# A four-layer graph network on one core: row numbers for the gathers read in place, and other places in device memory for its tables

### Which function is being tuned?

```python
x = _layernorm(x + gin(x))     # segment_sum(x[dst], src) + x, then W1 (256x512) + b1, W2 (512x256) + b2
x = _layernorm(x + gcn(x))     # twice: h = x @ W; segment_sum(h[src] * dinv[src] * dinv[dst], dst), self loops
                               # included; relu between the two
x = _layernorm(x + hop(x))     # x, A x and A A x side by side, @ W (768x256) + b; A x = segment_sum(weight * x[dst], src)
x = _layernorm(x + gat(x))     # xt = x @ W; alpha = softmax over 4 heads of leaky_relu(l[src] + r[dst]);
                               # out = sum over heads of alpha * xt[dst], repeated for each head
```

### Which lines change?

- GpSimd reads the row numbers from the whole table (`end`, `other`, `hop_index`, the ends of the edges) and no longer from a ring; VectorE's copies and the semaphore `indexed` are gone.
- GpSimd's gathers are written out for all 392 tiles of a phase and no longer in a loop. Except in the gat phase they wait for the use of older buffers by half groups (4 tiles).
- Counting of the sources: 21 groups are counted beside the first sort, and 28 in gin_e; it was 22 and 27. The end of the count comes after group 27 of gin_e.
- `sorted_src` has 4 NP elements where it had 2 NP (NP = 50,176, 4 bytes each), and a tensor that nothing uses stands between z1 and z2. It has 74 * 1024 elements of 4 bytes.
- In the preparation the row of zeros is sent after the first three of nine loads.

```diff
+HALF = 4
+GAP = 74 * 1024
...
-def copy_ahead(s, g, b, copies):
-    if isinstance(g, int):
-        for k in ((0, 1, 2) if g == 0 else (2,)):
-            if g + k < s.NG:
-                copies(g + k, (b + k) % R)
-    else:
-        copies(g + 2, (b + 2) % R)
...
-        self.part = self.s.NG - self.s.full
+        self.counted_beside = self.s.full // R * R + R
+        self.part = self.s.NG - self.counted_beside
...
 def edge_phase(...):
-                def body(g, b):
-                    if not first(g):
-                        e.wait_ge(summed, (g - R + 1) * G)
-                    e.wait_ge(indexed, g + 1)
-                    e.nop(nofuse=True)
-                    for t in range(G):
-                        gather(e, rows[b][:, t, :], table[:, :], index[b][:, t:t + 1]).then_inc(got[b][t // Q], 16)
-
-                run_groups(e, s, body)
+                for n in range(T):
+                    g, b, t = n // G, n // G % R, n % G
+                    if t % HALF == 0 and g >= R:
+                        e.wait_ge(summed, n - R * G + HALF)
+                        e.nop(nofuse=True)
+                    gather(e, rows[b][:, t, :], table[:, :], tabs["other"][:, n:n + 1]).then_inc(got[b][t // Q], 16)
...
-                def copies(g, b):
-                    if not first(g):
-                        wait_free(e, got, g, b)
-                    e.tensor_copy(index[b][:, :], cols(tabs["other"], g)).then_inc(indexed, 1)
-
                 def body(g, b, counting=False):
-                    copy_ahead(s, g, b, copies)
-                    if counts and isinstance(g, int) and g == s.full:
-                        counts.ends(e, prepare[4])
...
+                    if counts and isinstance(g, int) and g == counts.counted_beside - 1:
+                        counts.ends(e, prepare[4])
...
 def node_phase(...):          # hop_phase and gat_phase likewise
+                for n in range(T):
+                    g, b, t = n // G, n // G % R, n % G
+                    if t % HALF == 0 and g >= R:
+                        e.wait_ge(added if summed_in else summed, n - R * G + HALF)
+                        e.nop(nofuse=True)
+                    if g < R or present is None:
+                        ins = gather(e, A[b][:, t, :], runs[:, :], end[:, n:n + 1])
+                    else:
+                        ins = gather_present(e, A[b][:, t, :], runs[:, :], end[:, n:n + 1], s.NP)
+                    ins.then_inc(got[b][t // Q], 16)
...
 def gnn_stack(nc, a, out):
-        sorted_src, sorted_dst = dram("sorted_src", (2 * s.NP,)), dram("sorted_dst", (s.NP, 4))
-        z1, z2, x3 = (dram(n, (s.NP, D)) for n in ("z1", "z2", "x3"))
+        sorted_src, sorted_dst = dram("sorted_src", (4 * s.NP,)), dram("sorted_dst", (s.NP, 4))
+        z1 = dram("z1", (s.NP, D))
+        dram("gap", (GAP,))
+        z2, x3 = (dram(n, (s.NP, D)) for n in ("z2", "x3"))
```

More of the change, by code:

```diff
@@ L143, in wait_group @@
         wait_rows(e, got, g, b, t, per_tile)
-def wait_free(e, got, g, b, per_tile=1):
-    for q in range(G // Q):
-        e.wait_ge(got[b][q], (g - b) * (16 * Q * per_tile // R))
 def gather(e, out, table, index):
@@ L269, in _ @@
                             ).then_inc(loaded, 16)
-            e.wait_ge(zeroed, 1)
-            e.dma_start(runs[s.NP:s.NP + 1, :], c.zero_row[0:1, :]).then_inc(zero_put, 16)
+                if dst is edges["key"]:
+                    e.wait_ge(zeroed, 1)
+                    e.dma_start(runs[s.NP:s.NP + 1, :], c.zero_row[0:1, :]).then_inc(zero_put, 16)
+            e.wait_ge(loaded, 16 * 9)
             e.wait_ge(zero_put, 16)
-            e.wait_ge(loaded, 16 * 9)
 class Network:
@@ L1067, in edge_phase @@
         sem = semaphores(nc, ctx, f"{name}")
-        index = [sb(f"index{b}", [P, G], I32) for b in range(R)]
         flag = [sb(f"flag{b}", [P, G], F32) for b in range(R)]
@@ L1079, in edge_phase @@
             ctx.enter_context(nc.psum_tensor(f"{name}_run_ps{t}", [P, 512], F32)) for t in range(RUNS)]
-        indexed, flagged, summed, wrote = sem("indexed"), sem("flagged"), sem("summed"), sem("wrote")
+        flagged, summed, wrote = sem("flagged"), sem("summed"), sem("wrote")
         copied = sem("copied")
@@ L1167, in body @@
                 def body(g, b, counting=False):
+                    counting = counting or (counts and isinstance(g, int) and g < counts.counted_beside)
                     if counting:
@@ L1216, in body @@
                     def body(g, b, counting):
+                        counting = counting or (isinstance(g, int) and g < counts.counted_beside)
                         if prepare and isinstance(g, int) and g in (1, 3):
                             prepare[1][g // 2](e)
-                        if isinstance(g, int) and g == s.full:
-                            counts.bases(e, prepare[4])
                         for t in range(G):
                             if counting:
-                                counts.count_tile(e, g + counts.part, t, isinstance(g, int) and g == s.full - 1 and t == G - 1)
+                                counts.count_tile(e, g + counts.part, t, isinstance(g, int) and g == counts.counted_beside - 1 and t == G - 1)
                             beside.count_tile(e, g, t)
+                        if isinstance(g, int) and g == counts.counted_beside - 1:
+                            counts.bases(e, prepare[4])
                     run_groups(e, s, body, 1)
@@ L1257, in ring @@
             return [sb(f"{n}{b}", shape, dt) for b in range(k)]
-        index, flag, factor = ring("index", [P, G], I32), ring("flag", [P, G], F32), ring("factor", [P, G], F32)
+        flag, factor = ring("flag", [P, G], F32), ring("factor", [P, G], F32)
         rows, run, made = ring("rows", [P, G, W], F32), ring("run", [P, G, D], F32), ring("made", [P, G, WIDE], F32)
@@ L1270, in hop_phase @@
         weighed_ps = [ctx.enter_context(nc.psum_tensor(f"{name}_weighed_ps", [P, 512], F32)), carry_ps]
-        indexed, flagged, weight_set, weighed, summed, turned, copied, multiplied, kept, wrote = (
-            sem("indexed"), sem("flagged"), sem("weight_set"), sem("weighed"), sem("summed"), sem("turned"),
+        numbered, flagged, weight_set, weighed, summed, turned, copied, multiplied, kept, wrote = (
+            sem("numbered"), sem("flagged"), sem("weight_set"), sem("weighed"), sem("summed"), sem("turned"),
             sem("copied"), sem("multiplied"), sem("kept"), sem("wrote"))
@@ L1283, in _ @@
             def _(e):
[L1284 to L1292, removed]
+                for n in range(T):
+                    g, b, t = n // G, n // G % R, n % G
+                    if t % HALF == 0 and g >= R:
+                        e.wait_ge(summed, n - R * G + HALF)
+                        if first_hop:
+                            e.wait_ge(numbered, g - R + 1)
+                        e.nop(nofuse=True)
+                    gather(e, rows[b][:, t, :], table[:, :], index_of[:, n:n + 1]).then_inc(got[b][t // Q], 16)
                 e.wait_ge(fix_sum, 1)
@@ L1397, in _ @@
                 e.memset(run[R - 1][:, G - 1, :], 0.0).then_inc(flagged, 1)
[L1399 to L1402, removed]
                 def keep(g, b, t):
@@ L1427, in body @@
                             wait_group(e, got, g, b)
-                            e.tensor_copy(cols(next_index, g), rows[b][:, :, D])
+                            e.tensor_copy(cols(next_index, g), rows[b][:, :, D]).then_inc(numbered, 1)
                         e.wait_ge(weighed, g * G + (t + 1))
@@ L1514, in ring @@
             return [sb(f"{n}{b}", shape, dt) for b in range(k)]
-        index = ring("index", [P, G], I32)
         A, X, O = ring("A", [P, G, AW], F32), ring("X", [P, G, XW], F32), ring("O", [P, G, OW], F32)
@@ L1527, in node_phase @@
         out_ps = [ctx.enter_context(nc.psum_tensor(f"{name}_out_ps{b}", [P, 512], F32)) for b in range(RINGS)]
-        indexed, factored, added, turned, copied, multiplied, summed = (
-            sem("indexed"), sem("factored"), sem("added"), sem("turned"), sem("copied"), sem("multiplied"), sem("summed"))
+        factored, added, turned, copied, multiplied, summed = (
+            sem("factored"), sem("added"), sem("turned"), sem("copied"), sem("multiplied"), sem("summed"))
         halved, measured, chain, root_asked, root_done, factors, normed = (
@@ L1706, in _ @@
             def _(e):
[L1707 to L1710, removed]
                 def copy_factors(g, b):
@@ L2008, in ring @@
             return [sb(f"{n}{b}", shape, dt) for b in range(k)]
-        index = ring("index", [P, 2, G], I32)
         A, X, O = ring("A", [P, G, D], F32), ring("X", [P, G, D], F32), ring("O", [P, G, D], F32)
@@ L2024, in gat_phase @@
         out_ps = [ctx.enter_context(nc.psum_tensor(f"gat_out_ps{b}", [P, 512], F32)) for b in range(2)]
-        indexed, turned, copied, multiplied, kept = (sem("indexed"), sem("turned"), sem("copied"),
```

(9 more changed lines are left out.)

### What does the profiler show before the change?

One profiled execution on the slowest core, in us unless ns is written; L12 is line 12 of the kernel. 1 busy time (PEld: TensorE's weight loads), 2 busy tenths in 40 slices (PEclk: granted clock), 3 DMA queues, 4 the chain that ended last, 5 costly groups with the idle time before them and its releaser, 6 DMA issues. The chain is left out here.

```text
span 6096.0 us, 93486 instructions
## 1 busy us (share of the span) xinstructions
PE 3816.8 (63%) x17737; PEld 2756.1 (45%) x17737; DVE 4172.6 (68%) x12638; ACT 3399.2 (56%) x8743; POOL 4166.0 (68%) x4331
## 2 busy tenths in 40 slices
PE   5664499910038881003776779989989896666665
PEld 1110277710026660002544567767777774444443
DVE  9777689967752326786777766656667775777776
ACT  9783266632335553334766755556656674556555
POOL 0777577757777776777555557767767776777775
PEclk9655699955569995556998999999999998888787
DMA  0666599956679995667777778989989995555554
GB/s 7 199 199 212 178 300 296 296 191 206 207 232 290 291 291 185 207 206 240 271 256 263 263 259 317 319 290 316 318 287 294 314 315 171 157 163 154 159 162 131
DMA packets 387729, 1434.30 MB, mean 235 GB/s; under 512 B 100154, under 2 KB 156776, under 8 KB 281304
## 3 DMA queue, kind: packets, MB, share of 16 engines
q1 hardware_dynamic: 186120, 936.23, 42.1%
q0 software_dynamic: 201424, 496.26, 30.6%
HBM read 882.77 MB, written 570.26 MB: 238 GB/s over the span
## 5 line engine op out<-in xcount | busy, mean ns | idle before, releaser
L153 POOL DMA_INDIRECT gcn_e_rows<-z,gcn_e_index x784 | 757.9, 967 | 303.3 <-issue 223.0
L1345 PE MATMUL hop_e_out_ps<-w_hop,hop_e_hT 128*128 128x260 f32 x3136 | 831.8, 388 | 0.0
L1634 PE MATMUL gcn_n_out_ps<-w_gcn,gcn_n_hT 128*128 128x256 f32 x3136 | 827.7, 388 | 0.0
L1165 ACT ACTIVATE gcn_e_run<-gcn_e_run_ps 128x256 f32<-128x256 f32 x784 | 300.9, 384 | 717.5 <-DVE gcn_e_run_ps L1142 686.9
L1228 PE MATMUL gcn_e_carry<-gcn_e_run,dst_fix 128*128 128x256 f32 x4 | 2.4, 714 | 1026.3 <-ACT gcn_e_run L1165 1026.3
L153 POOL DMA_INDIRECT gin_e_rows<-in_x,gin_e_index x392 | 385.2, 983 | 278.1 <-DVE gin_e_index L1117 166.3
L1634 PEld LDWEIGHTS gcn_n_out_ps<-w_gcn,gcn_n_hT 128*128 128x128 f32 x3136 | 549.8, 196 | 44.5 <-DVE gcn_n_O L1752 0.2
L1345 PEld LDWEIGHTS hop_e_out_ps<-w_hop,hop_e_hT 128*128 128x128 f32 x3136 | 537.2, 191 | 67.6 <-ACT hop_e_hT L1377 12.1
L1683 ACT ACTIVATE gcn_n_hT<-gcn_n_hT_ps 128x256 f32<-128x256 f32 x784 | 300.9, 384 | 475.9 <-PE gcn_n_hT_ps L1621 475.8
L1142 DVE SCALAR_TENSOR_TENSOR gcn_e_run_ps<-gcn_e_run_ps,gcn_e_flag,gcn_e_rows 128x256 f32<-128x256 f32 x784 | 386.3, 493 | 245.6 <-DMA gcn_e_rows<-z,gcn_e_index 211.8
L159 POOL DMA_INDIRECT gcn_n_A<-runs,gcn_n_index x360 | 366.7, 1019 | 266.7 <-DVE gcn_n_index L1710 164.3
(11 more groups left out here) (379 smaller groups left out, 11418.2 us busy)
## 6 DMA issues: line engine op xcount, KB each, us to landing
gcn_n_X<-z SPq DMA_DIRECT2D x98, 1024.0 KB
runs<-gcn_e_run SPq DMA_DIRECT2D x96, 1024.0 KB
x<-gcn_n_O SPq DMA_DIRECT2D x49, 1040.0 KB
hop<-hop_e_made SPq DMA_DIRECT2D x49, 1040.0 KB
hop_e_first_made<-hop SPq DMA_DIRECT2D x49, 1040.0 KB
hops<-hop_e_made SPq DMA_DIRECT2D x49, 1040.0 KB
hop_n_X<-x SPq DMA_DIRECT2D x49, 1040.0 KB
z<-gin_n_O SPq DMA_DIRECT2D x49, 1024.0 KB
```

The costliest lines, as they stand in the source:

```text
L153: return e.indirect_dma_start(out=out, out_offset=None, in_=table, in_offset=bass.IndirectOffsetOnAxis(ap=index, axis=0))
L1165: e.activation(run[b][:, t, :], run_ps[t % RUNS][:, 0:D], ACT.Copy).then_inc(copied, 1)
L1345: last = e.matmul(out_ps[o][:, 0:WIDE], hT[t % RINGS][:, k, :], weight[:, k, :], start=(k == 0), stop=(k == KC - 1))
L1634: last = e.matmul(dst, hT[o][:, k, :], weight[:, k, :], start=(k == 0 and bias is None), stop=(k == KC - 1))
```

### How fast was the old version?

| | |
|---|---|
| time, median of 3 runs | 6108.3 us (6107.31 to 6114.01) |
| profiled execution, own time | 6097.73 us |
| its span | 6096.0 us |
| VectorE (DVE) busy | 4172.6 us, 68% |
| GpSimd (POOL) busy | 4166.0 us, 68% |
| TensorE (PE) busy | 3816.8 us, 63% |
| ScalarE (ACT) busy | 3399.2 us, 56% |
| DMA | 1434.30 MB, mean 235 GB/s |

### What happened to the run time?

Faster: a run takes 1.8% less time than it did.

The kernel after takes 5996.68 us (median of 4 runs, 5994.87 to 6005.71), the kernel before 6107.81 us in the same comparison: a ratio of 0.9819, with a 95% interval of 0.9802 to 0.9836.

The account below looks back on a forecast made before the run. The prediction took GpSimd's gathers to pace most phases and VectorE the second gcn layer's node phase. Savings of 12, 20, 10 and 5 us, together 47 us, led to 6060 us, between 6000 and 6105 us.

Parts of the forecast that it names:

- VectorE sets the pace of the second gcn layer's node phase: Second gcn layer's node phase: VectorE's three passes over each tile set the pace, at 107 gathers in 200 us.
- GpSimd's 164.3 us of waits for row numbers mostly become waits for buffers: Same phase: GpSimd's 164.3 us of waits for VectorE's copies of row numbers mostly turn into waits for used-up buffers.
- Only the copy leaves VectorE's chain: Same phase: 49 copies of 0.15 us, with the wait beside each some 0.25 us, save 12 us.
- Waits for copies in mid phase go: Phases that GpSimd paces: 14 us in gin's node phase, 7 us in its edge phase, 20 us put for all.
- Phases start about 1 us earlier each: Start of ten phases: a gather no longer waits for VectorE's first copy, about 1 us each, 10 us.
- One group less to count in the first sort: Count that ends late in the sort, 6.7 us, loses one of its 22 groups: 5 us.
- The unused tensor between z1 and z2 may help: Device memory: the gap changes which rows of z1 and z2 lie in step; unpriced, it widens the range's fast side.
- GpSimd's long straight code may cost 0.02 us for each gather: GpSimd's written-out gathers: fetching their code costs 86 us over 4,312 gathers, giving 6147 us; slower overall had 0.11.

### Why the prediction had the sign right and the size wrong

The main cause of the gain is VectorE's loop in the second gcn layer's node phase. Before, VectorE stood still at each of the loop's ten jumps back, for 7.7 us on average, while its instructions were fetched again; in the changed kernel it does not. With nothing but 48 tiny memsets ahead of that loop, which move it within the instruction stream, the kernel before got faster to a ratio of 0.9838 (0.9822 to 0.9855), against 0.9819 (0.9802 to 0.9836) for the whole change. With VectorE's old copies put back into that loop alone, read by nobody, the changed kernel lost the whole gain (0.9991, 0.998 to 1.0002). On the chip of these runs that phase took 713.9 us with the stalls, 623.3 us with the loop only moved, and 613.2 us with the change but the old places in device memory: about 90 us are the fetching, some 9 us for each jump back, and about 10 us the copies.

That the sign came out was luck for the greater part. The prediction had no term for VectorE's fetching, and the fetching stopped because the change happened to shorten and move that loop. With the rest of the change in place and only that loop's copies put back, nothing was won.

- **VectorE sets the pace of the second gcn layer's node phase, and GpSimd's 164.3 us of waits for row numbers mostly become waits for buffers.** Right about the pace. The waits became waits for buffers where VectorE's stalls stayed: with VectorE's unread copies put back into the changed kernel, GpSimd waited for no copy, but 97.6 us in 400 us for VectorE's addition. In the changed kernel itself the stalls are gone, and only 39.2 us of waits for buffers are left in the phase. In the kernel before with its loop moved, GpSimd still waited 57.1 us in 400 us for copies, at nearly full speed. So the wait for a copy named what came last, and not the cause.
- **Only the copy leaves VectorE's chain: 49 copies at 0.25 us, 12 us.** This is the step that failed. The copies themselves were sized well: about 10 us, from 623.3 us with the loop moved to 613.2 us. But the phase went from 715.1 to 612.9 us. The prediction put VectorE's pace down to its three passes over each tile and gave VectorE's idle time no term, and VectorE was busy only 300 of 400 us. The missing time was in the profile before: waits with no reason ("issue") ahead of two copies that follow each other, 33.4 and 19.7 us in the 400 us from 2900 to 3300 us, once in every fourth group.
- **Waits for copies in mid phase go: 20 us. Phases start about 1 us earlier each: 10 us.** Neither shows in the time. From gin_e's start to gcn2_n's, five phases took 6.8 us more in sum after the change. In gin's node phase (gin_n) GpSimd's last gather starts 499.7 us after the first gather instead of 510.6, and the time from there to the next phase's first gather grew from 36.8 to 51.1 us. The DMA engines were already full there (a share of 1.02 from 900 to 1160 us), so GpSimd ran ahead of work that ended no earlier.
- **One group less to count in the first sort: 5 us.** Right in size: the first gather starts 6.9 us earlier, and the 6.7 us wait at the end of the sort is gone. What part of that is the count, what the first copy of row numbers and what the row of zeros that is sent earlier, was not taken apart.
- **The unused tensor between z1 and z2 may help.** No effect shows: 0.9997 (0.9987 to 1.0006) for the kernel before with the new places alone, and 0.9811 (0.9791 to 0.983) for the changed kernel without them.
- **GpSimd's long straight code may cost 0.02 us for each gather, and the time is then 6147 us.** It does not: 236 gathers in 300 us of the first gcn edge phase, before and after. Fetching did decide the result, but that of VectorE's loop, and the change took it away.

What the experiments leave open is where exactly the boundary between two fetched pieces lies. Moving the loop of 279 instructions by 48 was enough, so its length alone is not the cause; whether the changed kernel got rid of the fetching by its 15 instructions fewer or by the loop's other place was not taken apart. The Trainium skill's page "Runtime: NRT & Kernel Launch", section "Instruction fetch mechanics", gives 32 KiB for 512 instructions, so that 8 KB, the size of a packet in the trace, would be 128 instructions (an estimate from that page). In such pieces the loop before, whose second stall comes 5 instructions in, would reach into four pieces, and the moved loop and the loop after into three. That fits all of the kernels that ran here, but the boundary was not searched for step by step.

The same section of the Trainium skill's page has refills of 16 KiB (256 instructions) and room for two of them, so that a loop of 279 would have to be fetched anew only where it reaches into three (an estimate from that page). The runs show another size. The packets that go with this loop are of 8 KB, five in each turn. And the loop before and the loop with the unread copies put back start 382 instructions apart in the compiled programs (branch labels not counted) and stall after 5 and after 3 instructions, so that their boundaries lie 384 apart, three times 128; in pieces of 256 only one of the two could have a boundary there.

### What carries over to other kernels?

An engine that sets the pace and is not busy must be waiting for something: look for idle time with the reason "issue" whose count is that of a loop's turns, and for packets of the instruction queue in a stretch where only loops run. If both are there, move the loop by some tens of cheap instructions or shorten its body before anything else is tuned; here 48 memsets were worth 1.6%. Any later edit ahead of the loop moves it again, so look for the stalls anew after each. And a wait that names a tiny copy says who released the engine, not what the copy itself was waiting behind.

### What did the runs show of the hardware?

In the turn shown, the jump back of that loop made one of four groups last 21.5 us instead of some 12.1 us, in two stalls of 2.96 and 4.91 us and what it took to get all engines going again. A turn of four groups took 57.9 us before. On the chip of the experiments it took 57.8 us with the loop where it was, and 48.7 us with 48 instructions put in right ahead of it and no change to the loop itself: -1.6% of the whole kernel.

TensorE's granted clock followed. It was 0.90 on average from 3100 to 3300 us before, where TensorE waited up to 8.9 us for VectorE at each turn, and 1.00 (2.4 GHz) after, where no wait for VectorE was longer than 1.0 us. With only the loop moved it was 1.00 too, and 0.91 with the unread copies put back.
